# One program for both attentions and the quantised FFN, with turned scores in the first attention and a hand-laid memory map

**Profiler page.** The page is one execution under the profiler, slowest core; times in us unless marked ns, Lnnn a source line. Parts: engine busy times, 40 slices in busy tenths (PEclk is TensorE's granted clock), DMA queues, the critical chain, the costliest instruction groups (busy, mean ns, idle before and its releaser), DMA issues. The chain is left out here.

```text
span 515.1 us, 7095 instructions; the slowest of 8 cores (509.8 to 515.1 us)
## 1 busy us (share of the span) xinstructions
PE 413.5 (80%) x2905; PEld 255.7 (50%) x2905; DVE 166.8 (32%) x305; ACT 170.7 (33%) x285; POOL 9.5 (2%) x36
## 2 busy tenths in 40 slices
PE   3799999999947566556938999997896797796793
PEld 2798778877714352145615545543333343253251
DVE  1738644834934528840242111110100100101010
ACT  3675665776523126742322111211110110110100
POOL 2000000000000010000020000000000000000000
PEclk9799999999977876557967999997766767667779
DMA  6954730360450069998057999999999999999993
GB/s 215 339 190 141 249 123 0 109 219 0 141 186 0 1 185 332 339 346 297 4 170 253 310 341 330 347 345 349 342 305 347 349 344 351 344 331 326 345 344 130
DMA packets 19147, 125.17 MB, mean 243 GB/s; under 512 B 3172, under 2 KB 3300, under 8 KB 4268
## 3 DMA queue, kind: packets, MB, share of 16 engines
q1 hardware_dynamic: 19116, 124.72, 71.9%
HBM read 124.51 MB, written 0.20 MB: 242 GB/s over the span
## 5 line engine op out<-in xcount | busy, mean ns | idle before, releaser
L1173 PE MATMUL moe_gu<-ring,moe_xe 128*32 128x512 f32 x512 | 84.5, 743 | 14.9 <-DMA ring<-in_moe_gate 13.0
L1196 PEld LDWEIGHTS moe_fb<-moe_both,all_KT 128*128 128x128 f32 x512 | 72.5, 226 | 34.9 <-issue 32.9
L1314 DVE COPY all_KT<-moe_gu 128x512 f32<-128x512 f32 x32 | 22.1, 692 | 197.4 <-PE moe_gu L1173 197.4
L1196 PE MATMUL moe_fb<-moe_both,all_KT 128*128 128x24 f32 x512 | 75.7, 299 | 0.5 <-ACT all_KT L1250 0.5
L1250 ACT COPY all_KT<-moe_gu 128x512 f32<-128x512 f32 x32 | 18.7, 587 | 114.2 <-PE moe_gu L1173 114.2
L362 PE MATMUL front_units<-front_ctxT,front_w 128*128 128x362 f32 x192 | 37.8, 352 | 3.6 <-DVE front_w L567 3.6
L362 PEld LDWEIGHTS front_units<-front_ctxT,front_w 128*128 128x128 f32 x192 | 34.0, 203 | 5.3 <-DVE front_w L567 3.8
L1173 PEld LDWEIGHTS moe_gu<-ring,moe_xe 128*32 128x32 f32 x512 | 13.1, 120 | 47.2 <-issue 42.4
L365 PE MATMUL front_units<-front_w,front_ctxT 128*128 128x512 f32 (+1 forms) x144 | 35.7, 399 | 0.0
L365 PEld LDWEIGHTS front_units<-front_w,front_ctxT 128*128 128x128 f32 (+1 forms) x144 | 25.5, 181 | 7.2 <-issue 0.9
L1173 PE MATMUL moe_rb<-ring,moe_hT 128*32 128x512 f32 x128 | 21.0, 734 | 9.3 <-DMA ring<-in_moe_down 9.3
(11 more groups left out here) (240 smaller groups left out, 430.9 us busy)
## 6 DMA issues: line engine op xcount, KB each, us to landing
ring<-in_moe_gate SPq DMA_DIRECT2D x32, 1024.0 KB, 32.5
ring<-in_moe_up SPq DMA_DIRECT2D x32, 1024.0 KB, 32.9
ring<-in_moe_down SPq DMA_DIRECT2D x32, 1024.0 KB, 32.7
ring<-in_ffn SPq DMA_DIRECT2D x12, 1024.0 KB, 6.4
ring<-in_kv SPq DMA_DIRECT2D x4, 1024.0 KB, 9.5
ring<-in_ctx SPq DMA_DIRECT2D x2, 722.0 KB, 9.5
all_V<-in_wq SPq DMA_DIRECT2D x1, 1024.0 KB, 6.8
ring<-in_wo SPq DMA_DIRECT2D x1, 1024.0 KB, 5.7
```

What stands on the lines that cost most here:

```text
L1173: last = nc.tensor.matmul(bank[t * ST:(t + 1) * ST, :], operand(t), w[:, t * BANK:(t + 1) * BANK], start=start, stop=stop)
L1196: last = nc.tensor.matmul(fb[:, p % 2, at:at + CAP], parts[:, 2 * (p % 2) + k, t * P:(t + 1) * P], both[:], start=True, stop=True)
L1314: nc.vector.tensor_copy(parts[:, 2 * (p % 2) + 1, :], gu[:, (2 * p + 1) % 3, :]).then_inc(up_out, 1)
```

**Timings so far.**

| what | us |
|---|---|
| time, median of 3 runs (517.57 to 520.58) | 518.37 |
| the profiled execution | 516.77, its slowest core spans 515.1 |
| front, to the first statistics of the FFN | 0 to 151.7 |
| FFN, to the first statistics of the second attention | to 179.8 |
| second attention, to the first statistics of the mixture | to 260.7 |
| mixture | to 515.1 |

**Task.**

```python
x = x + tanh(g_xattn[0]) * attention_0(layernorm(x), ctx)      # 16 heads of 32; softmax of 100 x 722 scores
x = x + tanh(g_ffn[0])   * ternary_ffn(layernorm(x))           # 512 -> 2 x 2048 -> 512; weights rounded to -1, 0, 1
                                                               # by their mean magnitude, activations to 8 bits
x = x + tanh(g_xattn[1]) * attention_1(layernorm(x), ctx)      # a first softmax gives 3 features of each head; a small
                                                               # MLP of them gives its temperature; second softmax with it
x = x + tanh(g_ffn[1])   * expert_choice_moe(layernorm(x))     # 8 experts, 24 rows each, 512 -> 2 x 2048 -> 512
```

**Change tried.**

`front_stage`, `second_attention` and `quantised_stage` become `trunk_stage`: one block, whose engines each run one list of operations without a barrier. In it

- the first layer's key weights and the context arrive in quarters, and all 8 key units run side by side in 8 PSUM banks, quarter by quarter; the query projection comes after them and after the first value unit;
- the first attention works as the second one did: one pass of float32 scores for the row maxima, then turned scores, exponentials and values in 8 rounds of half the keys of four heads; its keys are no longer kept in two parts;
- the second layer's key units stand one in each round; its 6 value units stand behind the first attention and inside the FFN;
- rounding a piece takes one pass of VectorE instead of two, with ScalarE's Sign in place of the shift back;
- value biases are added by GpSimd, activation tables are loaded ahead of use by dummy operations;
- every tile has a fixed address; the expert ring has 22 slots, 19 of them filled before the mixture.

```diff
-RING_A, RING_B, RING_C = 4, 15, 4
-MOE_SLOTS = [2, 0, 1, 3] + list(range(RING_A, RING_A + RING_B + RING_C))
+OWN, AFTER_FIRST, AFTER_VALUES, AFTER_FFN, AFTER_SECOND = range(0, 7), range(7, 10), range(10, 15), range(15, 20), range(20, 22)
+MOE_SLOTS = [6, 0, 1, *AFTER_FIRST, 2, 3, *AFTER_FFN, *AFTER_VALUES, 5, 4, *AFTER_SECOND]
 NSLOT = len(MOE_SLOTS)
...
+class Turned:
+    def scores(self, pe, n):
+        c, half = n // ROUNDS, n % ROUNDS
+        pe.wait_ge(self.parts_ready, 1 if c == 0 else 2)
+        if n >= 1:
+            pe.wait_ge(self.exp_done, n)
+        for g in range(HPC):
+            r = slice(g * DH, (g + 1) * DH)
+            nc.tensor.matmul(self.banks[:, g, 0:CHUNKS * NQ], S.ones_r[r, :], S.top_parts[r, c, :].unsqueeze(1).broadcast_to([DH, CHUNKS, NQ]),
+                             start=True, stop=False, skip_group_check=True)
+        for t in range(CHUNKS):
+            j = CHUNKS * half + t
+            for g in range(HPC):
+                r = slice(g * DH, (g + 1) * DH)
+                last = nc.tensor.matmul(self.banks[0:SIZES[j], g, t * NQ:(t + 1) * NQ], self.KT[r, c, j * P:j * P + SIZES[j]], self.queries[r, c, 0, :],
+                                        start=False, stop=True, skip_group_check=True)
+        last.then_inc(self.turned_mm, 1)
...
+def trunk_stage(nc, S, A):
...
             def _(sp):
+                quarter("w", 0)
+                quarter("ctx", 0)
+                quarter("w", 1)
+                quarter("ctx", 1)
                 sp.dma_start(S.X[0:NQ, :], A["x"]).then_inc(x_in, 16)
+                for i in (2, 3):
+                    quarter("w", i)
+                    quarter("ctx", i)
...
+                expert_pieces(0, 1)
+                load("wq", 1)
+                expert_pieces(1, 3)
+                sp.wait_ge(T0.pv_mm, DC * ROUNDS)
+                sp.wait_ge(Q.bias_added, 1)
+                expert_pieces(3, 6, own_slots=False)
+                load("wo", 1)
+                expert_pieces(6, 8)
+                sp.wait_ge(ffn_mm, 1)
+                expert_pieces(8, 13, own_slots=False)
+                sp.wait_ge(kv_mm, NUNITS)
+                expert_pieces(13, 18, own_slots=False)
+                expert_pieces(18, 19)
...
             def _(pe):
+                for i in range(DC):
+                    for n, (sw, sc) in enumerate(((0, 0), (1, 0), (0, 1))):
...
+                        for u in range(V0):
+                            last = nc.tensor.matmul(unit_bank(u)[:, 0:cols.stop - cols.start], W[0][:, sw, i * D + o * P:i * D + (o + 1) * P], ctxT[:, sc, i, cols],
+                                                    start=(i == 0 and n == 0), stop=(i == DC - 1 and n == 2))
...
+                Q.transpose(pe, 0, big[:, 0, :])
+                unit(V0)
+                Q.project(pe, 0, big[:, 1, :], piece("wq", 0))
...
+                for p in range(NH // 2):
+                    first_score(2 * p)
+                    first_score(2 * p + 1)
+                    fill(at, min(end, at + VALUE_FILL))
+                    at = min(end, at + VALUE_FILL)
+                pe.wait_ge(max0_ready, NH + 1)
+                T0.transpose_tops(tops0)
+                pe.wait_ge(v_ready, KC)
+                for n in range(DC * ROUNDS):
+                    T0.scores(pe, n)
+                    unit(K1 + n, add_sum=2 if K1 + n == SUM_UNIT else None)
+                    if n >= ROUNDS and n % ROUNDS == 0:
+                        T0.project(pe, n // ROUNDS - 1)
+                    T0.weigh(pe, n)
+                unit(V1, 0, UNIT_MM // 2)
+                T0.project(pe, DC - 1)
+                unit(V1, UNIT_MM // 2)
+                unit(V1 + 1)
+                pe.wait_ge(xq_ready, 1)
                 for c in range(DC):
+                    last = nc.tensor.transpose(tb[:, 0, c * NQ:(c + 1) * NQ], S.xn[0:NQ, c * P:(c + 1) * P], S.ident[0:NQ, 0:NQ])
+                last.then_inc(xqT_mm, 1)
+                unit(V1 + 2, 0, 3)
...
+                unit(V1 + 2, 3)
+                unit(V1 + 3)
...
+                last.then_inc(ffn_mm, 1)
+                unit(V1 + 4)
+                Q.transpose(pe, 1, tb[:, 0, :])
+                unit(V1 + 5, 0, 3)
+                Q.project(pe, 1, tb[:, 1, :], piece("wq", 1))
+                unit(V1 + 5, 3)
...
             def _(act):
+                def between_rounds(n):
+                    if n in (0, 2):
+                        ternary(1, 1 + n // 2)
+                    elif n in (1, 3):
+                        magnitude(2, 1 + n // 2)
+                    elif n == 4:
+                        w_high_halves(3)
+                    elif n == 5:
+                        ternary(1, 3)
+                    else:
+                        ternary(2, n - 6)
                 for n in range(DC * ROUNDS):
+                    T0.exponentials(act, n)
+                    keys_out(K1 + n, 2 if K1 + n == SUM_UNIT else None)
+                    between_rounds(n)
...
             def _(dve):
+                def round_piece(n, k):
                     r = piece("f", 4 * n + k)
-                    link(nc.vector.tensor_scalar(r, r, w_scale[:, n:n + 1], 1.0, ALU.mult, ALU.min))
-                    nc.vector.tensor_scalar(r, r, -1.0, ROUND, ALU.max, ALU.add).then_inc(rounded, 1)
+                    nc.vector.tensor_scalar(r, r, S.w_scale[:, n:n + 1], ROUND, ALU.mult, ALU.add).then_inc(rounded, 1)
...
 def mixture_stage(nc, S, A, out):
...
-                for n in range(NSLOT - RING_C, NSLOT):
+                for n in range(NSLOT - 3, NSLOT):
                     S.load_expert_piece(sp, n)
                 for n in range(NSLOT, NPIECES):
                     sp.wait_ge(w_used, n - NSLOT + 1)
                     S.load_expert_piece(sp, n)
```

More of the change, by code:

```diff
@@ L90, in sem, with __init__, __call__ @@
         return self.sems[-1]
-def add_slots(S, m, first, count):
-    S.ring += [m.ctx.enter_context(m.nc.sbuf_tensor(f"ring{first + n}", [P, PIECE], F32))[:] for n in range(count)]
+class Place:
+    BYTES = {F32: 4, F32R: 4, BF16: 2, FP8: 1}
+    def __init__(self, nc, at, end):
+        self.nc, self.at, self.end = nc, at, end
+    def __call__(self, name, shape, dt=F32):
+        size = self.BYTES[dt]
+        for n in shape[1:]:
+            size *= n
+        at, self.at = self.at, (self.at + size + 31) // 32 * 32
+        assert self.at <= self.end, (name, self.at, self.end)
+        return self.nc.alloc_sbuf_tensor_at(name, shape, dt, offset=at)
 class Chain:
@@ L150, in normalise, with __init__ @@
[L150 to L164, removed]
+    def __init__(self, nc, S, m):
+        self.nc, self.S, self.xn, self.xnT = nc, S, S.xn, S.xnT
+        self.xn_ready, self.xnT_mm, self.xnT_ready, self.q_mm, self.q_out, self.bias_scaled, self.bias_added = (
+            m.sem(n) for n in ("xn_ready", "xnT_mm", "xnT_ready", "q_mm", "q_out", "bias_scaled", "bias_added"))
@@ L206, in front_stage @@
+def trunk_stage(nc, S, A):
     with ExitStack() as ctx:
-        m = Mem(nc, ctx, "front")
+        m = Mem(nc, ctx, "trunk")
         sem = m.sem
[L209 to L216, removed]
@@ L244, in front_stage @@
-        where, before, holder = {}, {}, {}
-        for kind, n, slot in PLAN:
-            where[kind, n] = slot, sum(s == slot for s, _ in where.values())
-            before[kind, n] = holder.get(slot)
-            holder[slot] = kind, n
-        halves = slice(0, PIECE // 2), slice(PIECE // 2, PIECE)
-        read = {"ctx": ctx_ready, "w": w_ready, "f": tern_ready}
+        mlp, DM = A["mlp"], S.DM
+        big = m.ps("big", [P, 8, BANK])
+        KT0, VT0, KT1, VT1, ctxT, W, tern = S.KT0, S.VT0, S.KT1, S.VT1, S.ctxT, S.W, S.tern
@@ L252, in piece @@
         def piece(kind, n):
-            return S.ring[where[kind, n][0]]
+            return S.ring[TURN[kind, n][0]]
         def arrived(kind, n):
-            slot, turn = where[kind, n]
+            slot, turn = TURN[kind, n]
             return S.ring_in[slot], 16 * (turn + 1)
-        UNITS = [u for layer in range(2) for u in [("K", layer, g) for g in range(2 * DC)] + [("V", layer, j) for j in range(KC)]]
-        K_BEFORE = [sum(v[0] == "K" for v in UNITS[:u]) for u in range(len(UNITS) + 1)]
@@ L262, in front_stage @@
-        NU = len(UNITS) // 2
-        STEPS = NH + LAG + 1
-        UNIT_MM = DC * len(SPLIT)
-        FILL = -(-NU * UNIT_MM // STEPS)
-        def ended_in(h):
-            return [u for u in range(NU, 2 * NU) if ((u - NU + 1) * UNIT_MM - 1) // FILL == h]
-        SUM_STEPS = (6, 14)
-        def bank_of(u):
-            return units[:, u % 4 if u < NU else u % 2, :]
-        def left(u):
-            kind, layer, g = UNITS[u]
-            return (k_high, K_BEFORE[u + 1]) if kind == "K" and layer else (kv_out, u + 1 - max(0, K_BEFORE[u + 1] - 2 * DC))
@@ L733, in _, with quarter @@
-                sp.dma_start(b2_col[:], mlp["b2"]).then_inc(mlp_in, 16)
-                sp.dma_start(b3_all[:], mlp["b3"].broadcast_to([P, 1])).then_inc(mlp_in, 16)
```

(208 more changed lines are left out.)

1160 lines of the change are left out of this document (463 added, 697 removed).

**After the run.** Run time went down by 4.7%.

The changed kernel takes 494.8 us (median), against 518.81 us for the kernel before on the same chip: a ratio of 0.9533, with a 95% interval of 0.9498 to 0.9568. 483 us was forecast, between 474 and 495, so the time lies only just inside that range. The four runs took 493.52, 493.65, 495.96 and 506.76 us; in the last one die had a lower clock, and the ratio leaves it out. The profiled execution took 493.52 us and spans 491.8 us on its slowest core.

The account below looks back on a forecast made before the run. The prediction took the stream of expert weights to bound the mixture. Its terms, -31 us (front), -7 us (FFN and second attention) and +3 us (lost ring slot), made about -35 us, so 483 us, between 474 and 495.

Parts of the forecast that it names:

- only an earlier mixture pays: Mixture: bound by expert weights at about 340 GB/s from its first product, so the change pays only by starting it earlier.
- the lost ring slot: Expert ring: 74 pieces instead of 73 are left at the mixture's first product, +3 us.
- Taking the second layer's value units: Front: the second layer's six value units leave it but for half of one, -16 us.
- the forecast price: First attention: eight turned rounds, each some 2.6 us, 21 us in all, replace transposes and values of 11.7 + 19.5 us.
- The waits that the prediction feared in each round: Rounds and heads: TensorE waits about 1.5 us a time for ScalarE and VectorE; 521 us with lost slot; slower: 0.02.
- the term of the front: Front: ends some 32 us earlier, less about 2 us of waits for the maxima; entered in the sum as -31 us.
- 7 + 16 + 10: Front: -7 us from early keys, -16 us from value units leaving, -10 us from turned rounds.
- the 7 us for an early start of the keys: Front: quarters start keys about 13 us earlier, but the 6.3 us query projection now stands on the path: -7 us.
- ScalarE's work in a round: Turned rounds: ScalarE's 1.2 + 0.75 + 1.9 us is shorter than TensorE's 5, the argument against the feared waits.
- 7 us from the FFN and the second attention: FFN and second attention: two barriers, table loads and small transfers go, and TensorE's clock is better: -7 us.
- the better clock that was forecast: FFN and second attention: a TensorE kept busy by value units has a better clock, part of the -7 us there.

**Why the prediction was right in kind and 12 us too hopeful.**

The forecast was that only an earlier mixture pays, since the stream of expert weights bounds all behind its first product, and that the lost ring slot (a 1 MB buffer for expert weights) costs 3 us. The mixture started 27.2 us earlier on the median core, and the kernel gained 24 us (518.81 to 494.8). That earlier start is the cause of the gain. The variants of the changed kernel bear it out: in the two that lie farthest apart the mixture started at 221.9 and at 240.1 us, 18.2 us apart, and their times are 0.9342 and 0.9672 of the kernel before's, 17 us apart. The earlier start came from the front, 24.0 us shorter, and from the second attention, 4.6 us shorter. The mixture's length grew by 3.1 us on the slowest core and 3.7 us by the medians, which agrees with the 3 us for the slot. At its start the kernel before issues four pieces (261.1 to 262.5 us) and the next at 277.2 us; the changed one issues three (234.6 to 235.6 us) and the next at 250.7. No kernel was run with the slot put back.

Taking the second layer's value units (the products that make its values) out of the front was right. With four of the six run ahead of the FFN again, the kernel took 1.4%, or 7.2 us, longer, and the FFN grew from 28.95 to 34.85 us. That the turned rounds (scores with the keys on the partitions, which need no transposes) would replace transposes and values at the forecast price rests on the trace alone: eight rounds with their eight key units took 39.6 us, against 21 us forecast for the rounds and 19.6 us that the key units kept TensorE busy. The transposes were not put back by themselves. The waits that the prediction feared in each round did not come: TensorE was busy for 39.56 of the 39.60 us.

The step that failed was the term of the front, 31 us forecast (7 + 16 + 10, which is 33 and not "some 32", less 2) and 24.0 measured, and in it the 7 us for an early start of the keys, which came to nothing. The keys did start at 8.0 us instead of 19.8. But TensorE then stood idle from 25.8 to 42.6 us on the slowest core, and for 6.4 to 13.0 us on the others. ScalarE had to take the keys out of PSUM, and had two magnitude passes (sums over pieces of the FFN's weights) ahead of that in its list; the pieces landed at 37 and 40 us. Delaying the keys' start to 17.5 us in this kernel cost nothing (0.9539 of the time of the kernel before, against 0.9533). Moving ScalarE's and VectorE's key operations ahead gave 1.3%, 6.6 us. The prediction compared ScalarE's work in a round with TensorE's and found it shorter. That was true where it looked, in the rounds, and said nothing of the one place where ScalarE's list waits for a transfer.

Mending the order returned only about half of the hole. On its slowest core the scores then started 12.1 us earlier and the rounds 5.7 us earlier: the fourth piece of the first FFN matrix landed at 47.3 us, and TensorE waited for the sum of its magnitudes. How much more an earlier order of those transfers would give was not tried.

The second term that was mis-sized was 7 us from the FFN and the second attention. The second attention gave 4.6 us; the FFN became 0.8 us longer, although the better clock that was forecast came (0.94 of full speed against 0.76). GpSimd's additions of the value bias, new in the change, ran beside four VectorE operations of the FFN's serial chain (operations that each wait for the one before) and lengthened them from about 0.5 us to between 1.3 and 1.6 us each. With the additions moved behind the FFN it took 25.48 us, 3.5 us less, and the kernel 3.0 us less, by ratios whose intervals just overlap. In each of the four pairs VectorE ended 0.28 to 0.29 us after GpSimd. The Trainium skill, "SBUF — State Buffer", section "Who interferes with whom", says that VectorE's `tensor_scalar` in its two-port modes and a GpSimd operation lock one port pair against each other, and that whoever comes second "fully blocks". The trace agrees that one of the two is held up until the other is done. Which one it is does not follow from the order in which the rows start: in the pair at 136.1 us VectorE's row starts 0.02 us first and VectorE is held up, and at 66.58 us a GpSimd addition that starts 0.31 us ahead of a VectorE `tensor_scalar` of 128x2048 took 2.73 us, where others take 1.3, while VectorE kept its 1.28.

The two losses, 6.6 and 3.0 us, were mended together and gave 9.9 us (ratio 0.9342), most of the 12 us between forecast and result.

**What to carry to other kernels.**

An engine's list is part of the critical path wherever it holds an operation that waits for a transfer ahead of one that frees a buffer: write each list in the order in which its inputs really arrive, with landing times read from a trace and not from bytes issued. A wait marked "issue" ahead of a matmul can be a PSUM bank not yet emptied, as the 16.7 us here were; look at what the emptying engine was waiting for. Work moved to an idle engine can still cost time on a serial chain, if it slows the engine that runs the chain: GpSimd's bias additions cost the FFN 3.5 us.

**What the runs showed of the hardware.**

Small transfers that are issued early can land late: the two gates, 1 KB each, issued at 8.5 and 8.9 us with about 4.7 MB issued ahead of them on the same queue, let ScalarE go on only at 26.3 us. Issuing them ahead of the rest was not tried.

The idle time cost a little more than its length. While TensorE stood still, between 25 and 42 us, the mean granted clock was 0.61 of full speed. From 43.0 to 47.2 us it was 0.66, and the value unit that ran there took 4.24 us. In the kernel with the keys taken out first and the bias additions late, TensorE came to the same unit after 0.45 us of idling, the clock was 1.00, and it took 3.05 us:

```profile
26.60 0.53 PE L184 MATMUL trunk_big<-ident,xn 100*128 100x100 f32 x4 [0.45 <-issue]
27.00 3.05 PE L501 MATMUL trunk_big<-w,ctxT 128*128 128x512 f32 x12
```

The interference of VectorE and GpSimd goes both ways: in the front of the changed kernel, beside VectorE's rounding passes over the FFN's weights, two of GpSimd's additions took 2.73 and 3.06 us instead of about 1.3.
